# Linear attention: the state product moved to tokens on partitions, a state of 17 columns a head, and gate logits in four column groups

### What does this kernel compute?

```python
# linear attention, 16 heads of 16 channels
q_prime = elu(q) + 1; k_prime = elu(k) + 1
kv_cumsum = cumsum(einsum('bhld,bhle->bhlde', k_prime, v), axis=2)
context = einsum('bhld,bhlde->bhle', q_prime, kv_cumsum)
norm = einsum('bhld,bhld->bhl', q_prime, cumsum(k_prime, axis=2))
out = (context / (norm[..., None] + EPS)) @ out_w + out_b
# routing
logits = xt @ gate_w + gate_b          # 256 channels -> 32 experts
top_w, top_i = top_k(softmax(logits), 2)
pos = running count of each expert     # decides the row of the expert's queue
```

### Which lines change?

The state product is taken out of `context`. `transpose_context` now turns the context by matrix products with the identity, which leave the PSUM accumulation open, and adds to it two products with the queries as weights and the state as the moving operand, of 8 heads times 17 columns each. State and update keep 17 columns a head (16 values and the ones), in place of 32. VectorE updates the state after it has divided the context, in place of before. The router makes its logits with the gate weights as weights, the four tiles of a group in four column groups of 32, turned (experts on partitions); ScalarE copies them, and TensorE turns them back.

```diff
 # Router (BANKS is 2 in moe_route, 1 in the linear attention)
+    def copy_logitsT(self, act, g):
+        act.wait_ge(self.lT_in_psum, g + 1)
+        if g >= 1:
+            act.wait_ge(self.logits_in_psum, g)
+        self.nc.scalar.activation(self.logitsT[:], self.pLT[g % self.BANKS], ACT.Copy).then_inc(self.lT_ready, 1)
...
-        for j in range(GT):
-            for k in range(DK):
-                last = nc.tensor.matmul(self.pL[g % self.BANKS][:, j, :],
-                                        self.xnT[g % self.BANKS][:, k, j * P:(j + 1) * P], self.gw[:, k, :],
+        for k in range(DK):
+            for j in range(GT):
+                last = nc.tensor.matmul(self.pLT[g % self.BANKS][j * self.E:(j + 1) * self.E, :], self.gw[:, k, :],
+                                        self.xnT[g % self.BANKS][:, k, j * P:(j + 1) * P],
                                         start=(k == 0), stop=(k == DK - 1))
-        last.then_inc(self.logits_in_psum, 1)
+        last.then_inc(self.lT_in_psum, 1)
+
+    def turn_logits(self, pe, g):
+        pe.wait_ge(self.lT_ready, g + 1)
+        self.nc.tensor.transpose(self.pL[g % self.BANKS].rearrange("p t e -> p (t e)"), self.logitsT[:],
+                                 self.cst["ident"][:]).then_inc(self.logits_in_psum, 1)
 # moe_route, ScalarE and TensorE
-            in_turn([(1, lambda g: router.copy_xnT(act, g)), (2, lambda g: router.ratio_of(act, g))])
+            in_turn([(1, lambda g: router.copy_xnT(act, g)), (2, lambda g: router.ratio_of(act, g)),
+                     (1, lambda g: router.copy_logitsT(act, g))])
...
-                     (1, lambda g: router.logits_of(pe, g))])
+                     (1, lambda g: router.logits_of(pe, g)), (1, lambda g: router.turn_logits(pe, g))])
 # linear_attention, UW = BD + 1
-        state, added = ph.sb("state", [P, DK, HT * VW]), ph.sb("added", [P, DK, HT * VW])
+        state, added = ph.sb("state", [P, DK, HT, UW]), ph.sb("added", [P, DK, HT, UW])
...
                     router.logits_of(pe, g - 1)
+                    router.turn_logits(pe, g - 1)
...
-                b, chunk, width = j % 2, slice(j * P, (j + 1) * P), HT * VW
+                b, width = j % 2, HT * UW
                 if k == 0:
-                    pe.wait_ge(state_step, after(2 * c - 1))
                     pe.wait_ge(o_step, after(c - 1))
...
-                    nc.tensor.matmul(pC[:, tokens], state[:, k, half * P:(half + 1) * P], qk[p][:, k, chunk],
-                                     start=True, stop=False)
                     for hh in range(HQ):
                         last = nc.tensor.matmul(pC[hh * VW:(hh + 1) * VW, tokens], v1[b][:, HQ * q + hh, :],
-                                                scores[b][:, HQ * q + hh, :], start=False, stop=True)
+                                                scores[b][:, HQ * q + hh, :], start=True, stop=True)
...
                         last = nc.tensor.matmul(pU[:, m * width:(m + 1) * width], kt[b][:, m * P:(m + 1) * P],
-                                                v1[b][:, m * HT:(m + 1) * HT, :].rearrange("p h e -> p (h e)"),
-                                                start=True, stop=True)
+                                                v1[b][:, m * HT:(m + 1) * HT, 0:UW], start=True, stop=True)
...
-            def transpose_context(c):
+            def transpose_context(c, p, j):
                 pe.wait_ge(cT_ready, after(c))
                 for q in range(H // HQ):
-                    last = nc.tensor.transpose(pC[:, q * P:(q + 1) * P], ctxT[:, q, :], ident[:])
+                    nc.tensor.matmul(pC[:, q * P:(q + 1) * P], ctxT[:, q, :], ident[:], start=(q == 0), stop=False)
+                pe.wait_ge(state_step, after(2 * c - 1))
+                heads = pC[:].rearrange("p (k h e) -> p k h e", k=DK, e=VW)
+                for k in range(DK):
+                    last = nc.tensor.matmul(heads[:, k, :, 0:UW], qk[p][:, k, j * P:(j + 1) * P], state[:, k],
+                                            start=False, stop=(k == DK - 1))
                 last.then_inc(ctx_in_psum, 1)
 # ScalarE, linear attention: after the copy of ctxT in a group's last step
+                if j == 3 and g >= 1:
+                    router.copy_logitsT(act, g - 1)
 # VectorE, linear attention
-                own = spread(spread(cst["head_block"][:, :, 0], 2, VW), 1, DK)
-                nc.vector.tensor_tensor(added[:].rearrange("p k (h e) -> p k h e", e=VW),
-                                        pU[:].rearrange("p (k h e) -> p k h e", k=DK, e=VW), own, ALU.mult
-                                        ).then_inc(state_step, 1)
+                own = spread(spread(cst["head_block"][:, :, 0], 2, UW), 1, DK)
+                nc.vector.tensor_tensor(added[:], pU[:, 0:DK * HT * UW].rearrange("p (k h e) -> p k h e", k=DK, e=UW), own,
+                                        ALU.mult).then_inc(state_step, 1)
                 dve.wait_ge(state_step, after(2 * c))
+                dve.wait_ge(ctx_in_psum, after(c))
                 nc.vector.tensor_tensor(state[:], state[:], added[:], ALU.add).then_inc(state_step, 1)
...
-                if before:
-                    next_state(c - 1)
                 if second:
                     take_output(c - 2)
                 if before:
                     normed_context(c - 1)
+                    next_state(c - 1)
```

More of the change, by code:

```diff
@@ L296, with __init__ @@
 class Router:
-    def __init__(self, nc, ph, NT, E, C, x_res, norm, cst, xe, gather_row, weight, sources, pT, pL, pC):
+    def __init__(self, nc, ph, NT, E, C, x_res, norm, cst, xe, gather_row, weight, sources, pT, pL, pC, pLT):
         self.nc, self.NT, self.E, self.C, self.x_res, self.norm, self.cst = nc, NT, E, C, x_res, norm, cst
         self.xe, self.gather_row, self.weight, self.SOURCES = xe, gather_row, weight, sources
-        self.pT, self.pL, self.pC, self.BANKS = pT, pL, pC, len(pT)
+        self.pT, self.pL, self.pC, self.pLT, self.BANKS = pT, pL, pC, pLT, len(pT)
         self.gw, self.gb = ph.sb("gw", [P, DK, E]), ph.sb("gb", [P, E])
@@ L306, in __init__ @@
         self.xnT = [ph.sb(f"route_xnT{p}", [P, DK, GW]) for p in range(self.BANKS)]
+        self.logitsT = ph.sb("logitsT", [P, P])
         self.logits, self.work, self.work2, self.equal = (
@@ L320, in __init__ @@
          self.gap_ready, self.ratio_ready, self.picked_ready, self.counts_in_psum, self.place_step, self.rows_ready,
-         self.cleared) = (ph.sem("route_" + n) for n in (
+         self.cleared, self.lT_in_psum, self.lT_ready) = (ph.sem("route_" + n) for n in (
              "gate_loaded", "xn_ready", "xT_in_psum", "xnT_ready", "logits_in_psum", "pick_step", "gap_ready",
-             "ratio_ready", "picked_ready", "counts_in_psum", "place_step", "rows_ready", "cleared"))
+             "ratio_ready", "picked_ready", "counts_in_psum", "place_step", "rows_ready", "cleared", "lT_in_psum",
+             "lT_ready"))
         self.scattered = ph.pool_dma_sems("scattered", sources)
@@ L399, in copy_xnT @@
         if g >= self.BANKS:
-            act.wait_ge(self.logits_in_psum, g - self.BANKS + 1)
+            act.wait_ge(self.lT_in_psum, g - self.BANKS + 1)
         self.nc.scalar.activation(self.xnT[g % self.BANKS][:], self.pT[g % self.BANKS], ACT.Copy
                                   ).then_inc(self.xnT_ready, 1)
+    def copy_logitsT(self, act, g):
[3 more added lines that the diff above has]
+        self.nc.scalar.activation(self.logitsT[:], self.pLT[g % self.BANKS], ACT.Copy).then_inc(self.lT_ready, 1)
     def ratio_of(self, act, g):
@@ L466, in moe_route @@
         pT = [ph.ps(f"pT{p}", [P, DK, GW]) for p in range(2)]
-        pL, pC = ([ph.ps(f"{n}{p}", [P, GT, E]) for p in range(2)] for n in ("pL", "pC"))
+        pL = [ph.ps(f"pL{p}", [P, 2, GT, E]) for p in range(2)]
+        pC = [ph.ps(f"pC{p}", [P, GT, E]) for p in range(2)]
+        assert GT * E == P
         norm = GroupNorm(nc, ph, "norm", NT, stats, mean, rstd, cst["neg_half"])
         router = Router(nc, ph, NT, E, C, x_res, norm, cst, xe, gather_row, weight, 4,
-                        [b[:] for b in pT], [b[:] for b in pL], [b[:] for b in pC])
+                        [b[:] for b in pT], [b[:, 0] for b in pL], [b[:] for b in pC],
+                        [b[:, 1].rearrange("p t e -> p (t e)") for b in pL])
         ZW = 2048
@@ L1279, in linear_attention @@
     VW = 2 * BD
+    UW = BD + 1
     HQ = P // VW
@@ L1318, in linear_attention @@
         router = Router(nc, ph, NT, E, C, x_res, norm_after, cst, xe, gather_row, weight, 2, [pF[:]],
-                        *([pF[:, b, 0:GT * E].rearrange("p (t e) -> p t e", e=E)] for b in range(2)))
+                        *([pF[:, b, 0:GT * E].rearrange("p (t e) -> p t e", e=E)] for b in range(2)),
+                        [pF[:, 0, GT * E:2 * GT * E]])
         w_loaded, b_in_psum, bias_ready, setup = (ph.sem(n) for n in ("w_loaded", "b_in_psum", "bias_ready", "setup"))
@@ L1495, in step @@
```

(4 more changed lines are left out.)

### What did one profiled run look like?

How to read it: one execution, slowest core, us unless ns; L and a number is a source line. 1 busy time by engine, 2 the same in 40 slices (tenths; PEclk the granted TensorE clock), 3 DMA queues, 4 the chain that set the end, 5 groups by cost and what they waited for, 6 DMA issues and landing times. The chain is left out here.

```text
span 3547.4 us, 62031 instructions
## 1 busy us (share of the span) xinstructions
PE 2873.8 (81%) x21631; PEld 2089.3 (59%) x21631; DVE 2606.2 (73%) x4773; ACT 1708.7 (48%) x1742; POOL 1839.5 (52%) x1061
## 2 busy tenths in 40 slices
PE   4399999769889499999858976687877878776599
PEld 4399999746666399999737941132322323222398
DVE  7477777567777477777676656788887888888565
ACT  1132333223222133333232239899899998997022
POOL 4433333333332333333371049999999999997100
PEclk9999999979899699999958989899998999999799
DMA  5354555311110255445341000032130321313300
GB/s 205 127 175 169 173 166 177 115 40 31 37 39 22 101 170 173 169 165 178 115 113 35 0 31 1 7 72 48 37 72 8 72 53 32 72 24 75 77 24 24
DMA packets 241199, 303.77 MB, mean 86 GB/s; under 512 B 99012, under 2 KB 203752, under 8 KB 234984
## 3 DMA queue, kind: packets, MB, share of 16 engines
q1 hardware_dynamic: 214972, 246.06, 23.2%
q0 software_dynamic: 19456, 53.77, 4.4%
q10 hardware_dynamic: 6576, 1.37, 0.2%
HBM read 224.57 MB, written 72.37 MB: 84 GB/s over the span
## 5 line engine op out<-in xcount | busy, mean ns | idle before, releaser
L2231 POOL TENSOR_TENSOR window_pair<-window_feat 128x1056 f32<-128x1056 f32 x512 | 1117.8, 2232 | 45.5 <-PE window_pW L2098 32.9
L2186 ACT ACTIVATE window_pair<-window_pair,tables_offset 128x2048 f32<-128x2048 f32 x512 | 997.1, 1997 | 41.6 <-POOL window_pair L2231 21.9
L2098 PE MATMUL window_pW<-window_pair,tables_reduce 128*32 128x512 f32 x4096 | 567.6, 637 | 191.1 <-ACT window_pair L2186 176.5
L2291 DVE TENSOR_TENSOR window_pair<-window_feat,window_pB 128x992 f32<-128x992 f32 x512 | 600.4, 1181 | 61.7 <-PE window_pW L2098 60.5
L73 POOL TENSOR_TENSOR moe_experts_w2l<-moe_experts_w2s,moe_experts_w2h 128x2048 fp32r<-128x2048 f32 x64 | 295.3, 4613 | 608.3 <-DVE moe_experts_w2h L68 608.3
L682 ACT ACTIVATE moe_experts_h<-moe_experts_pH,moe_experts_b1T 128x308 f32<-128x308 f32 x512 | 257.0, 518 | 445.6 <-PE moe_experts_pH L82 416.9
L80 PE MATMUL moe_experts_pY<-moe_experts_w2h,moe_experts_hTh 128*128 128x256 f32 (+1 forms) x1536 | 440.9, 287 | 25.5 <-DVE moe_experts_yo L734 25.3
L82 PE MATMUL moe_experts_pY<-moe_experts_w2h,moe_experts_hTl 128*128 128x256 f32 (+1 forms) x1536 | 431.4, 281 | 0.0
L81 PE MATMUL moe_experts_pY<-moe_experts_w2l,moe_experts_hTh 128*128 128x256 f32 (+1 forms) x1536 | 431.1, 281 | 0.0
L68 DVE CAST moe_experts_hTh<-moe_experts_h 128x308 fp32r<-128x308 f32 x512 | 199.7, 390 | 242.9 <-ACT moe_experts_h L682 242.9
L2098 PEld LDWEIGHTS window_pW<-window_pair,tables_reduce 128*32 128x32 f32 x4096 | 90.5, 111 | 414.8 <-ACT window_pair L2186 278.1
(11 more groups left out here) (343 smaller groups left out, 5627.3 us busy)
## 6 DMA issues: line engine op xcount, KB each, us to landing
moe_experts_w1s<-in_L_ffn_w_dram SPq DMA_DIRECT2D x64, 1024.0 KB, 4.9
moe_experts_w2s<-in_L_ffn_w_dram SPq DMA_DIRECT2D x64, 1024.0 KB, 5.5
window_wide<-window_band SPq DMA_DIRECT2D x64, 512.0 KB, 6.2
moe_experts_xr<-xe SPq DMA_DIRECT2D x64, 256.0 KB
ye<-moe_experts_yo POOLq DMA_DIRECT2D x64, 256.0 KB, 5.4
window_band<-window_prob SPq DMA_DIRECT2D x32, 512.0 KB, 4.9
xe<-moe_route_zeros SPq DMA_DIRECT2D x9, 1024.0 KB, 16.2
moe_experts_b2s<-in_L_ffn_b_dram SPq DMA_DIRECT2D x64, 128.0 KB, 5.2
```

Of the source, the lines that this page charges most:

```text
L2098: last = nc.tensor.matmul(pW[q * FT:(q + 1) * FT, b, :], wt["reduce"][:, k].rearrange("p two h k -> p (two h k)"), pair[st % RING][:, q, : ...
L2186: nc.scalar.activation(pair[st % RING][:], pair[st % RING][:], ACT.Gelu, bias=wt["offset"][:, st:st + 1]).then_inc(s["gelu_ready"], 1)
L2231: nc.gpsimd.tensor_tensor(pair[st % RING][:, :, DVE_TOKENS:GW], feat[p][:, :, st + 1 + DVE_TOKENS:st + 1 + GW], feat[p][:, :, W + DVE_TOKE ...
L2291: nc.vector.tensor_tensor(pair[st % RING][:, :, 0:DVE_TOKENS].rearrange("p (b q) t -> p b q t", q=HALF), feat[p][:, :, st + 1:st + 1 + DVE ...
```

### What were the times without the change?

| | us |
|---|---|
| median of three runs | 3549.67 (3546.0 to 3551.44) |
| span of the profiled execution | 3547.4 |
| PE busy / weight loads | 2873.8 (81%) / 2089.3 (59%) |
| DVE busy | 2606.2 (73%) |
| ACT busy | 1708.7 (48%) |
| POOL busy | 1839.5 (52%) |

### Faster or slower?

About level: a run takes 0.31% less time than it did.

The changed kernel takes 3538.82 us (median of 14 runs, 3529.57 to 3548.43) against 3550.4 us of the kernel before (14 runs, 3546.0 to 3555.2). The ratio is 0.9969, 95% interval 0.9959 to 0.9979: about 11 us faster.

The account below looks back on a forecast made before the run. TensorE was taken to set the linear attention's pace, waiting for VectorE only in some steps. TensorE's sum nearly unchanged, small gains from logits and VectorE, against a later update: 0 to -12 us, taken as -5, 3545 us, range 3528 to 3560.

Parts of the forecast that it names:

- The narrower state: Linear attention, VectorE: two state operations shrink from 512 to 272 columns, 18 us less work, worth perhaps 0.5 us per group.
- the moved state product: Linear attention, TensorE: a chunk's state product, update and turning cost 4.2 us after against 4.1 before, so no gain.
- VectorE's part: Router's steps in the linear attention, where VectorE is late: narrower state operations gain perhaps 0.5 us for each of 7 groups.
- a dearer turning of the context: TensorE, each chunk: turning as 8 ordinary fp32 products costs 2.1 us, where 4 transposes cost 0.65 us.
- nothing is won in the sum: TensorE records of a chunk in the linear attention: 4.1 us before, 4.2 us after the change.
- The runs of narrow products: TensorE, linear attention: a possible gain, unsized, as four wide products no longer break up runs of narrow column-group products.
- The router's logits: Router on TensorE: 1.9 us a group falls to about 1; 1 to 2 us gained at both routing phases' ends.
- a shorter group end only lengthens the wait for the counts: Linear attention, group ends: time saved on the logits there becomes a longer TensorE wait for the router's running counts.
- The later state update: VectorE, behind the divided context and ahead of the router's chain: in the slower case, delays counts by 0.8 us per group.
- the prediction's way to the slower side: Logits' turn stalls 1 us, later update 0.8 us, in 7 groups: 12 us, about 3561 us; slower given 0.21.
- the wait for the copied logits: TensorE, turn of the logits after ScalarE's copy: in the slower case, a stall of about 1 us in each group.

### Why was the prediction right, and which of its steps missed?

The prediction was 3545 us, a gain of 5 us; measured were 3538.82 us and a gain of about 11. Direction and range held, but that the sum came out near is partly luck: two errors offset each other. The narrower state is worth 19 us by itself where 3.5 were given to it, and the moved state product, which was given nothing, takes some 10 of them back.

**The main cause of the gain is the narrower state update.** With nothing changed but the update's width (17 columns a head in place of 32), the kernel took 3530.92 us, ratio 0.9947 (0.993 to 0.9964), more than the whole change gained. TensorE's update product fell from 43.7 to 27.2 us, VectorE's work by 15.9 us. TensorE's busy time in the linear attention fell by 18.4 us (398.0 to 379.6) and its idle time did not grow (57.1 to 53.6), so the saving arrived: the stage took 433.2 us in place of 455.1. How much is TensorE's part and how much VectorE's was not separated. The prediction gave VectorE's part 3.5 us (0.5 us in each of 7 groups) and offset TensorE's against a dearer turning of the context. This term was mis-sized: both together measure 19 us.

**The moved state product costs more than it saves as things stand.** At 32 columns a head, the moved product with the later update made the kernel 34 us slower (1.0098); together with the narrow state it gave 0.9974 (0.9965 to 0.9984), less gain than the narrow state alone. The prediction added up TensorE's records and said that nothing is won in the sum. That step failed twice. First, the sum was wrong: it priced a record of the identity products that now turn the context, and one of the moved state product, at 0.26 us like the old state product's. They measure 39.6/256 = 0.155 and 20.7/128 = 0.16. The dear price belonged to the alternation of 128-wide and 32-wide products, not to the shape: the old state product itself, put in runs twice as long, fell from 66.9/256 = 0.26 to 51.4/256 = 0.20 us a record. At full clock before, a wide pair of records took 0.41 us and eight narrow ones 0.36:

```profile
999.73 0.49 PE L1441 MATMUL linear_pC<-linear_qk,linear_state 128*128 128x128 f32 x2
1000.14 0.42 PE L1444 MATMUL linear_pC<-linear_scores,linear_v 128*32 128x128 f32 x8
1000.50 0.49 PE L1441 MATMUL linear_pC<-linear_qk,linear_state 128*128 128x128 f32 x2
```

In the changed kernel, in runs, eight wide records take 0.89 us start to start (0.22 a pair) and sixteen narrow ones 0.57:

```profile
1117.05 0.64 PE L1461 MATMUL linear_pC<-linear_scores,linear_v 128*32 128x128 f32 x16
1117.62 0.73 PE L1467 MATMUL linear_pU<-linear_v,linear_kt 128*128 128x136 f32 x4
1118.19 1.02 PE L1495 MATMUL linear_pO<-linear_wout,linear_oT 128*128 128x256 f32 x4
1119.05 1.05 PE L1476 MATMUL linear_pC<-all_ident,linear_ctxT 128*128 128x128 f32 x8
1119.94 0.63 PE L1480 MATMUL linear_pC<-linear_state,linear_qk 128*128 128x136 f32 x4
```

The Trainium skill says in "TensorEngine Tiling (Array Packing)", Key Properties, that changing the tiling mode, and not just the tile, drains TensorE; this trace is in line with it, with 0.77 us for a wide pair and eight narrow records in alternation against 0.22 + 0.57/2 = 0.51 us in runs. By sums of overlapping records, the four groups of context, update and turning fell from 188.9 us (66.9 + 58.0 + 43.7 + 20.3) to 139.7 (39.6 + 47.8 + 31.6 + 20.7).

Second, that larger saving did not arrive, because the prediction treated TensorE's sum as the time. The whole linear attention in the kernel before, with the narrow update alone and in the changed kernel (stretch, its length, then the busy times of TensorE's products, its weight loads, VectorE, ScalarE and GpSimd, the granted clock, the DMA share and GB/s):

```profile
712.20:1167.30 455.10, 398.00 (x2948) 285.87 (x2948) 338.69 (x902) 121.59 (x215) 145.93 (x154) 0.88 0.10 32
711.90:1145.10 433.20, 379.57 (x2948) 274.15 (x2948) 322.51 (x903) 121.09 (x215) 146.17 (x154) 0.89 0.11 34
710.80:1160.10 449.30, 369.65 (x2955) 283.43 (x2955) 321.79 (x903) 121.89 (x222) 146.84 (x154) 0.82 0.10 33
```

Beside the narrow update alone, the changed kernel's TensorE is busy 9.9 us less in this stage but idle 26.0 us more (79.7 against 53.6), and the stage is 16.1 us longer. The waits for counts, scores, transposes and the logits' copy make up 25.6 us of that (58.6 us against 33.0, without the one at the phase's end). The turned context now comes after twelve records in place of four; VectorE, which no longer has the state update to do in that time, stands idle 20.7 us for it (0.3 us before). With the update put back into its old place by a second state buffer this idle time fell to 10.0 us, but the kernel gained nothing that could be resolved (0.9964 against 0.9969). So it is not shown that this idle time is what makes VectorE late for the router.

**The clock, which the prediction left out, turns these waits into slow work.** With a wait of 1.97 us the granted clock of TensorE fell from 1.00 to 0.50, and stayed there for about 9 us of full activity. Over 720 to 1140 us it was 0.89 before, 0.90 with the narrow update alone, and 0.83 in the changed kernel. With 19 useless products a group put where the router makes TensorE wait, the clock was 0.91 and the changed kernel took 3519.54 us, ratio 0.9904 (0.9888 to 0.9921), about 20 us under the changed kernel. The same products on the narrow update alone brought 0.9937 (0.992 to 0.9953) from 0.9947, although the clock rose there too, from 0.90 to 0.95: a higher clock is not worth the same in each kernel. So without these products the moved product, with the later update that came with it, is a loss (0.9974 against 0.9947, some 10 us); with them it is no loss, perhaps a gain (0.9904 against 0.9937, which includes the router's logits; the intervals just overlap). By the Trainium skill ("TensorE: Matmul & The Clock Gate", HAM oscillation — how this bites in real kernels), waits between bursts of products make each burst start at half clock; the trace agrees, where the router makes TensorE wait and once ahead of the scores, after waits of 1.71 us and more.

**The runs of narrow products** were named as a possible gain, and they are one on TensorE: with the wide and narrow products of the kernel before put in runs twice as long, their two groups fell by 27.0 us and TensorE's busy time in the stage by 15.6 us. In time it gave 0.9992 (0.9983 to 1.0002), nothing resolved and 6 us at most; the wait ahead of the router's transposes rose by 6.9 us.

**The router's logits** were given 1 to 2 us at the end of each of the two routing phases. With nothing else changed the kernel took 0.9997 (0.9987 to 1.0006) of the time before, an interval that holds both nothing and 4 us. Their 16 records a group fell from 16 x 9.3/80 = 1.9 us to 16 x 3.9/96 = 0.65, lower than the 1 us given. That in the linear attention a shorter group end only lengthens the wait for the counts held (15.0 to 17.6 us; the stage took 455.4 us, 455.1 before).

**The later state update**, part of the prediction's way to the slower side, was put at 0.8 us a group. With two state buffers and the update in its old place the changed kernel took 3535.78 us, 0.9964 (0.9951 to 0.9976) against 0.9969: not resolved. The same way put the wait for the copied logits, ahead of their turn, at about 1 us in each group; it measured 0.4 (3.2 us in 8).

### What carries over to other kernels?

Price a product from rows with the same neighbours: a record that stands between products of another tile size holds the cost of the change. When two engines hand work to and fro, a saving on one arrives only if its waits do not grow; look at what moves behind the handover and at the granted clock after each wait. Here, narrowing both sides of a handover brought 19 us at once, while 15.6 us of busy time saved on TensorE alone gave nothing that could be resolved.

### What was not expected of the hardware?

A wait of about 2 us was followed by some 9 us at half clock with TensorE fully busy. And useless work paid in one place: 32.0 us of products put into waits made the changed kernel about 20 us shorter, while the same products on the narrow update alone gave 3 us, not resolved.
